# Table look-ups for 512 samples at a time in a recommendation tower, with nine row buffers

### Which function is being tuned?

```python
e = jnp.stack([tbl_0[ids[:, 0]], ..., tbl_25[ids[:, 25]]], axis=1)      # (2048, 26, 128)
sd = jnp.einsum('bfd,bd->bf', e, dense)
ss = jnp.einsum('bfd,bgd->bfg', e, e)
iu, ju = jnp.triu_indices(26, k=1)
z = jnp.concatenate([dense, sd, ss[:, iu, ju]], axis=1)
h = jnp.concatenate([z, dense], axis=1)                                  # (2048, 607)
h = jnp.maximum(h @ W_top1 + b_top1, 0.0)                                # 512
h = jnp.maximum(h @ W_top2 + b_top2, 0.0)                                # 256
y = h @ W_top3
```

### What was edited?

The ten tables on chip are looked up for 512 samples at once, every second round's worth. A one-hot tile holds half a table's rows for 512 samples (125 x 4 x 512), so that a look-up is two halves of eight matmuls with 512 columns, into a whole PSUM bank. The vectors of the later 256 samples wait in `staged`, and for tables 0 to 4 those of the earlier 256 too, until `vecs` is free; ScalarE then copies them over, several tables in one instruction (`place_first`, `place_second`). Round 0 looks up all ten tables for rounds 0 and 1. After it, look-ups of the 512 samples to come are spread over two rounds, three tables at the start of each and two between the grams. Round 7 has none.

Around it: row buffers 12 -> 9; the tables land raw in space of their own, without waiting for a staging area; the ids of the first 512 samples are spread over the partitions by TensorE (a matmul with a column of the identity) instead of a broadcast DMA; the turns of round 0 lie between its look-ups; in the last round the PE does layer 2, turns, and the first two gram units before layer 1 of round 6; SyncE issues all reads of dots.

```diff
-ROW_BUFFERS = 12
-STAGINGS = 3
+ROW_BUFFERS = 9
...
-        onehot_space = sb("onehot", [P, ONEHOTS, M, NS], fp32r)
+        onehot_space = sb("onehot", [P, ONEHOTS, MH, WIDE], fp32r)
...
+        staged = sb("staged", [D, 15, NS])
...
-        look_ps = [ps(f"look_ps{b}", [P, NS]) for b in range(2)]
+        look_ps = [ps(f"look_ps{b}", [P, WIDE]) for b in range(2)]
...
+        def tables_ahead(i):
+
+            d, tables = ((i + 1) // 2, (2, 3, 4)) if i % 2 else (i // 2, (7, 8, 9))
+            return d, tables if i and d < DOUBLES else ()
+
+        def tables_between(i):
+
+            d, tables = ((i + 1) // 2, (5, 6)) if i % 2 else (i // 2 + 1, (0, 1))
+            return d, tables if d < DOUBLES else ()
...
+            def take(d, x):
+
+                act.wait_ge(looked_up, 2 * (d * X + x + 1))
+                if d:
+                    act.wait_ge(chip_placed, (2 * d - 1) * X + (2 if x < 2 else EARLY if x < EARLY else X))
+                bank = look_ps[x % 2]
+                if d == 0 or x >= EARLY:
+                    copy(vecs[:, :, G + 1 + x], bank[:, 0:NS]).then_inc(chip_placed, 1)
+                    copy(second_of(x), bank[:, NS:]).then_inc(looked_moved, 1)
+                else:
+                    copy(staged[:, 2 * x:2 * x + 2].rearrange("d a s -> d (a s)"), bank[:]).then_inc(looked_moved, 1)
+
+            def place_first(d):
+                act.wait_ge(looked_moved, d * X + EARLY)
+                copy(vecs[:, :, G + 1:G + 1 + EARLY].rearrange("d s x -> d x s"),
+                     staged[:, 0:2 * EARLY:2]).then_inc(chip_placed, EARLY)
+
+            def place_second(d, tables):
+                act.wait_ge(looked_moved, (d + 1) * X)
+                x, n = tables[0], len(tables)
+                at, step = (EARLY + x, 1) if x >= EARLY else (2 * x + 1, 2)
+                copy(vecs[:, :, G + 1 + x:G + 1 + x + n].rearrange("d s x -> d x s"),
+                     staged[:, at:at + (n - 1) * step + 1:step]).then_inc(chip_placed, n)
...
+                nc.vector.tensor_tensor(onehot[:, n % ONEHOTS], ids.unsqueeze(1).to_broadcast([TP, MH, WIDE]),
+                                        rows_at.unsqueeze(2).to_broadcast([TP, MH, WIDE]), ALU.is_equal).then_inc(onehot_ready, 1)
...
+            def look_up(d, x, half):
...
+                for m in range(half * MH, (half + 1) * MH):
                     for part in (table_hi, table_lo):
-                        last = nc.tensor.matmul(look_ps[x % 2][:], part[:, x, m, :], onehot[:, x % ONEHOTS, m, :],
+                        last = nc.tensor.matmul(look_ps[x % 2][:], part[:, x, m, :], onehot[:, n % ONEHOTS, m % MH, :],
                                                 start=(m == 0 and part is table_hi), stop=(m == M - 1 and part is table_lo))
...
+            spread_ids(0)
+            spread_ids(1)
+            for x in range(X):
+                look_up(0, x, 0)
+                look_up(0, x, 1)
+                if x + 2 < X:
+                    spread_ids(x + 2)
+                if 1 <= x <= FILLS:
+                    turn(0, x - 1)
+            gram(0, 0, 0)
+            look_up(1, 0, 0)
+            gram(0, 0, 1)
+            gram(0, 1, 0)
+            look_up(1, 0, 1)
+            gram(0, 1, 1)
+            gram(0, 2, 0)
+            look_up(1, 1, 0)
+            gram(0, 2, 1)
+            gram(0, 3, 0)
+            look_up(1, 1, 1)
+            gram(0, 3, 1)
+
+            for i in range(1, LAST):
+                d, (a, b, c) = tables_ahead(i)
                 if i >= 2:
                     layer2(i - 2, 0)
-                look_up(i, 2)
-                look_up(i, 3)
+                look_up(d, a, 0)
                 turn(i, 0)
+                look_up(d, a, 1)
...
+                d, tables = tables_between(i)
                 for u in (2, 3):
                     for half in (0, 1):
-                        if i + 1 < PAIRS:
-                            look_up(i + 1, u - 2, (half * M // 2, (half + 1) * M // 2))
+                        for x in tables[u - 2:u - 1]:
+                            look_up(d, x, half)
                         gram(i, u, half)
+
+
+            layer2(LAST - 2, 0)
+            turn(LAST, 0)
+            layer2(LAST - 2, 1)
+            turn(LAST, 1)
+            turn(LAST, 2)
+            turn(LAST, 3)
+            layer3(LAST - 2)
+            for u in (0, 1):
+                gram(LAST, u, 0)
+                gram(LAST, u, 1)
+            turn(LAST, 4)
+            turn(LAST, 5)
             layer1(LAST - 1, 0)
...
```

More of the change, by code:

```diff
@@ L59, in dlrm_tower @@
     assert all(table[f].shape[0] == TR for f in ON_CHIP) and TP * M == TR
-    BATCHES = X // IDS_BATCH
+    WIDE = 2 * NS
+    DOUBLES = PAIRS // 2
+    MH = M // 2
+    assert ONEHOTS == 2 and X == 10
     with ExitStack() as ctx:
@@ L84, in dlrm_tower @@
         dots_lo = sb("dots_lo", [P, KT, NS], fp32r)
-        h1_hi = sb("h1_hi", [P, C1, NS], fp32r)
-        h1_lo = dots_lo
+        h1_hi, h1_lo = dots_hi, dots_lo
+        late = [onehot_space[:, n].rearrange("p m (a s) -> p (m a) s", a=2) for n in range(ONEHOTS)]
+        late_lo = [slots[:, 0:C1] for slots in late]
+        late_hi = [slots[:, C1:2 * C1] for slots in late]
         h2 = sb("h2", [P, C2, NS])
-        mixed = sb("mixed", [P, NS])
+        mixed = h2[:, 0]
         ones = sb("ones", [P, 1])
@@ L110, in dlrm_tower @@
         scratch = [nc.dram_tensor(f"bounce{b}", (P, V * GS), fp32, kind="Internal").ap() for b in range(2)]
[L113 to L118, removed]
+        raw = [table_raw[:, x] for x in range(X)]
         w1 = [w1_raw[:, k] for k in range(KT)] + [dots[:, 0:2].rearrange("p k s -> p (k s)")]
@@ L125, in dlrm_tower @@
         rows_landed = [sem(f"rows_landed{r}") for r in range(ROW_BUFFERS)]
+        ids_first_landed = sem("ids_first_landed")
+        ids_first_ready = sem("ids_first_ready")
+        ids_spread = sem("ids_spread")
         ids_wide_landed = [sem(f"ids_wide_landed{r}") for r in range(IDS_BUFFERS)]
-        table_landed = [sem(f"table_landed{a}") for a in range(STAGINGS)]
+        table_landed = [sem(f"table_landed{x}") for x in range(X)]
         table_hi_ready = sem("table_hi_ready")
@@ L399, in relu2 @@
                 nc.scalar.activation(by_samples(h2[:, m, :]), by_dots(mlp_ps[m][:, 0, :]), ACT.Relu,
                                      bias=bias2[:, m:m + 1]).then_inc(h2_ready, 1)
[L402 to L424, removed]
+            for x in range(3):
+                prepare_table(x)
@@ new lines, in _, with second_half_of_512 @@
+            for x in range(X):
+                if x + 3 < X:
+                    prepare_table(x + 3)
+                take(0, x)
+                if 1 <= x <= FILLS:
+                    turn(0, x - 1)
+                if x == FILLS:
+                    place_dense(0)
+            act.wait_ge(w1_summed, 1)
+            for k in (KT - 1, 0, 1, 2):
+                copy(w1_hi[:, k], w1[k]).then_inc(w1_hi_ready, 1)
+            copy(w2_hi[:], w2_raw[:]).then_inc(w2_hi_ready, 1)
+            def second_half_of_512(i):
+                d = i // 2
+                to_come, tables = tables_ahead(i)
+                act.wait_ge(gram_ready, i * UNITS)
+                place_second(d, (0, 1))
+                if to_come < DOUBLES:
+                    take(to_come, 0)
+                    take(to_come, 1)
+                if i >= 2:
+                    relu2(i - 2, 0)
+                place_second(d, (2, 3, 4))
+                turn(i, 0)
+                for x in tables[0:1]:
+                    take(to_come, x)
+                if i >= 2:
+                    relu2(i - 2, 1)
+                turn(i, 1)
+                place_second(d, (5, 6, 7, 8, 9))
+                for x in tables[1:2]:
+                    take(to_come, x)
+                place_dense(i)
+                turn(i, 2)
+                if i < LAST:
+                    split(i - 1)
+                turn(i, 3)
+                for x in tables[2:3]:
+                    take(to_come, x)
+                turn(i, 4)
@@ new lines, in first_half_of_512 @@
+            def first_half_of_512(i):
+                d, tables = tables_ahead(i)
+                act.wait_ge(gram_ready, i * UNITS)
+                take(d, 5)
+                relu2(i - 2, 0)
+                turn(i, 0)
+                take(d, 6)
+                relu2(i - 2, 1)
+                place_first(d)
+                take(d, tables[0])
+                turn(i, 1)
+                place_dense(i)
+                take(d, tables[1])
+                turn(i, 2)
+                split(i - 1)
+                turn(i, 3)
+                take(d, tables[2])
+                turn(i, 4)
@@ L425, in _ @@
+            for i in range(1, PAIRS):
+                if i % 2:
+                    second_half_of_512(i)
+                else:
+                    first_half_of_512(i)
                 turn(i, 5)
-                if 0 < i < LAST:
-                    relu1(i - 1, 0)
+                if i == LAST:
```

(105 more changed lines are left out.)

261 lines of the change are left out of this document (106 added, 155 removed).

### What does the profiler show before the change?

The page is one execution under the profiler, slowest core; times in us unless marked ns, Lnnn a source line. Parts: engine busy times, 40 slices in busy tenths (PEclk is TensorE's granted clock), DMA queues, the critical chain, the costliest instruction groups (busy, mean ns, idle before and its releaser), DMA issues.

```text
span 577.5 us, 13744 instructions
## 1 busy us (share of the span) xinstructions
PE 405.8 (70%) x6256; PEld 363.7 (63%) x6256; DVE 243.4 (42%) x195; ACT 168.1 (29%) x217; POOL 256.0 (44%) x270
## 2 busy tenths in 40 slices
PE   2742621577757896569947799478874799799985
PEld 2742610366645796459945698367863688689875
DVE  4651810028710386006840089003770058548422
ACT  2330500123420154112522136011441124425612
POOL 6777476432753247440673426542465405500020
PEclk9876755569956799677976699676996689899999
DMA  8983431114421064112651156210542124403020
GB/s 191 242 213 112 87 95 50 28 30 122 108 60 28 22 146 103 48 28 78 113 97 29 33 116 105 65 33 22 147 99 54 28 78 104 92 3 106 3 83 7
DMA packets 39796, 46.33 MB, mean 80 GB/s; under 512 B 20607, under 2 KB 32602, under 8 KB 39740
## 3 DMA queue, kind: packets, MB, share of 16 engines
q1 hardware_dynamic: 25188, 27.29, 19.6%
q0 software_dynamic: 8416, 16.88, 12.4%
q10 hardware_dynamic: 6136, 1.30, 1.1%
HBM read 38.36 MB, written 7.09 MB: 79 GB/s over the span
## 4 chain that ended last, share of the span: by engine, by line
PE 59%; issue 21%; DVE 5%; another core or an unknown queue 4%; DMA 4%; ACT 3%; ACTq 1%; SPq 1%; DVEq 0%
PE look_ps L616 25%; PE gram_ps L643 14%; PE mlp_ps L662 10%; PE turn_ps L627 6%; DVE onehot L473 4%; PE mlp_ps L676 3%; ACT vecs L354 2%; DMA rows<-in_tbl 1%; DMA dots<-in_dense_t 1%; DMA bounce<-products 1%; SPq L308 1%; ACTq L444 1%; ACTq L384 1%; ACT table_hi L354 1%
## 5 line engine op out<-in xcount | busy, mean ns | idle before, releaser
L328 POOL DMA_INDIRECT rows<-in_tbl,ids_sb x256 | 251.0, 980 | 248.1 <-PE turn_ps L627 168.9
L616 PE MATMUL look_ps<-onehot,table_hi 125*128 125x256 f32 x640 | 180.1, 314 | 49.5 <-DVE onehot L473 27.6
L473 DVE TENSOR_TENSOR onehot<-ids_wide,row_ps 125x2048 fp32r<-125x2048 int32 x80 | 180.9, 2283 | 55.9 <-PE look_ps L616 32.9
L616 PE MATMUL look_ps<-onehot,table_lo 125*128 125x256 f32 x640 | 172.2, 302 | 0.1
L616 PEld LDWEIGHTS look_ps<-onehot,table_hi 125*128 125x128 f32 x640 | 134.5, 210 | 58.4 <-issue 50.6
L643 PE MATMUL gram_ps<-vecs 128*27 128x27 f32 x4096 | 87.5, 206 | 105.4 <-issue 101.6
L643 PEld LDWEIGHTS gram_ps<-vecs 128*27 128x27 f32 x4096 | 64.0, 117 | 131.3 <-issue 124.2
L616 PEld LDWEIGHTS look_ps<-onehot,table_lo 125*128 125x128 f32 x640 | 135.2, 211 | 1.8 <-issue 1.8
L354 ACT ACTIVATE vecs<-turn_ps 128x512 f32<-128x512 f32 x64 | 79.3, 1240 | 183.5 <-PE turn_ps L627 166.3
L486 DVE COPY products<-gram_ps 128x432 f32<-128x432 f32 x32 | 19.4, 605 | 247.6 <-remote 130.5
L354 ACT ACTIVATE vecs<-look_ps 128x256 f32<-128x256 f32 x80 | 54.6, 705 | 172.0 <-PE gram_ps L643 75.8
(11 more groups left out here) (70 smaller groups left out, 173.2 us busy)
## 6 DMA issues: line engine op xcount, KB each, us to landing
ids_wide<-in_ids_t SPq DMA_DIRECT2D x40, 256.0 KB
bounce<-products SPq DMA_DIRECT2D x7, 864.0 KB, 3.8
rows<-in_tbl,ids_sb POOLq DMA_INDIRECT x256
rows<-in_tbl SPq DMA_DIRECT2D x6, 448.0 KB
products<-in_tbl SPq DMA_DIRECT2D x4, 448.0 KB
dots<-bounce SPq DMA_DIRECT2D x42, 26.0 KB
dots<-bounce ACTq DMA_DIRECT2D x42, 26.0 KB
dots<-in_dense_t SPq DMA_DIRECT2D x8, 128.0 KB
```

What stands on the lines that cost most here:

```text
L328: nc.gpsimd.indirect_dma_start(out=rows[:, buffer, at, :], out_offset=None, in_=table[f], in_offset=bass.IndirectOffsetOnAxis(ap=ids_sb[:, ...
L473: nc.vector.tensor_tensor(onehot[:, x % ONEHOTS], ids_wide[0:TP, w % IDS_BUFFERS, x % IDS_BATCH, :].unsqueeze(1).to_broadcast([TP, M, NS]) ...
L616: last = nc.tensor.matmul(look_ps[x % 2][:], part[:, x, m, :], onehot[:, x % ONEHOTS, m, :], start=(m == 0 and part is table_hi), stop=(m ...
```

### How fast was the old version?

| what | value |
|---|---|
| median of 3 runs | 577.72 us (577.52 to 579.51) |
| profiled execution: its time / its span | 579.32 us / 577.5 us |
| busy: PE, DVE, ACT, POOL | 405.8, 243.4, 168.1, 256.0 us |
| chain that ended last: PE / issue / DVE / DMA / ACT | 59% / 21% / 5% / 4% / 3% |
| PE look_ps, both parts of a table | 1280 matmuls of 256 columns |
| PE gram_ps | 4096 matmuls; 105.4 us idle ahead of them, 101.6 of it "issue" |
| mean granted TensorE clock | 0.807 |

### What was predicted before the run?

TensorE was taken to carry the kernel, half its loss not arithmetic but gathers starving its instruction supply. Terms of minus 25, minus 25, plus 14 and minus 10 made minus 46, with plus 4 for ScalarE: 536 us, range 516 to 558.

### Faster or slower?

Change in run time: +1.8%.

The kernel after takes 587.35 us (median of 10 executions, 584.52 to 590.54) against 577.18 us for the kernel before on the same chip: a ratio of 1.0176, with a 95% interval of 1.0146 to 1.0205. It is slower by about 10 us, where 41 us less had been forecast. The executions of one kernel fall into two states a little apart; each ratio in this document compares the faster state of both kernels, so that it can differ slightly from the quotient of the medians.

What follows compares the result with a forecast made beforehand.

Steps and rivals of the forecast that it cites:

- plus 14 us in round 6: Round 6: with nine row buffers this round gathers too, plus 14 us.
- plus 4 us for congestion on ScalarE: ScalarE: extra copies out of the waiting area cause some congestion, plus 4 us.
- where the work lies: Whole kernel: wide look-ups save nearly no column time, some 8 us over 640 pairs; placement of work is what counts.
- step on rounds 1 to 5: Rounds 1 to 5: 11 instead of 15 us of look-ups ahead of the gram, gathers end about 5 us earlier; minus 25.
- step on round 0: Round 0: VectorE-bound, look-ups end near 74 us, gathers at 88 instead of 103, gram at 108 instead of 133; minus 25.
- long look-ups hide it: TensorE: gathers starve its instruction supply; long look-up matmuls hide this, short gram matmuls cannot.
- reading of the busier window: Kernel before, 120 to 140 us: 341 gram matmuls beside 3 gathers, against 14 beside 16 gathers between 80 and 100 us.
- step on round 7: Round 7: no look-ups, minus 10 us, the rest being uncovered wait.
- uncovered wait for the dots of round 6: Round 7: the rest, beyond the minus 10 us for having no look-ups, is waiting for these dots.
- gathers starve the gram: Gram: gathers starve TensorE's instruction supply; a round with gathers takes 68.3 us, the sixth, with few left, 47.8 us.
- rival that named about 590 us: ScalarE's wide copies cost 5 us in seven rounds, gram starved as before, round 6 pays 14: about 590 us; slower 0.04.

### Why was the prediction wrong?

Forecast were 536 us: minus 25 us in round 0, minus 25 us in rounds 1 to 5, plus 14 us in round 6, minus 10 us in round 7, and plus 4 us for congestion on ScalarE. The range of 516 to 558 us did not hold the 587.35 us.

**The main cause: the look-ups for 512 samples at a time gave almost none of the gain that was to pay for the rest.** Up to the end of round 5 the kernel gained 7.0 us (9.3 up to round 2, less 2.3 in rounds 2 to 5) where 50 us had been forecast. Against them stand 13.9 us in round 6, which had been foreseen, and about 11 us for the new order of the last round, which had not. Each of these two costs is larger than the 10 us by which the kernel is slower. With the order of the last round alone put back, the kernel took 0.9969 (0.992 to 1.0018) of the kernel before instead of 1.0176; with twelve of round 6's 28 gathers left out, 0.990.

**The step on rounds 1 to 5 (minus 25 us) failed: it booked as a gain what had only moved.** Eleven instead of 15 us of look-ups ahead of the gram was read as a gain; but the work had gone to behind the first half of the gram, where two tables take 7.3 instead of 3.8 us. In round 4 turn 5 comes 33.7 us after the start of the round instead of 36.0, and the rest of the round takes 34.6 instead of 31.7 us. Rounds 2 to 5 took 273.0 instead of 270.7 us. With the gathers after the first chunks left out of both kernels, these rounds take 159.7 us in the kernel after and 160.1 us in the kernel before. A wide look-up matmul of 0.230 us does the work of two narrow ones of 0.120 us: 0.010 us are saved, 6.4 us over all 640. The prediction had said as much (0.226 instead of 0.240 us, some 8 us in all), and then booked 50 us for where the work lies.

**The step on round 0 (minus 25 us) failed: up to round 2 the kernel was 9 us faster.** The look-ups of round 0 were forecast to end near 74 us. With the gathers held to four chunks ahead they do: the first gram starts at 70.9 us. With nine chunks ahead it starts at 104.7 us (72.3 us in the kernel before), because all engines stand still for long stretches while gathers are under way beside the look-ups. In the timeline of the kernel after, VectorE, ScalarE and GpSimd go on together at the end of such a stretch; in brackets is the idle time before, and "remote" is a releaser that the profile cannot name:

```profile
60.02 0.95 POOL L341 DMA_INDIRECT rows<-in_tbl,ids_sb  x1 [0.30 <-issue]
65.23 4.49 DVE L542 TENSOR_TENSOR onehot<-mlp_ps,row_id 125x2048 fp32r<-125x2048 f32 x2 [21.16 <-remote]
65.25 0.68 ACT L366 ACTIVATE vecs<-look_ps 128x256 f32<-128x256 f32 x1 [7.19 <-remote]
65.59 0.94 POOL L341 DMA_INDIRECT rows<-in_tbl,ids_sb  x1 [4.62 <-remote]
```

What the look-ups lost, the gram of round 0 won back: it ran with its gathers over, from 104.7 to 122.1 us, where that of the kernel before took from 72.3 to 131.4 us. The gathers are paid beside the one or beside the other; with four chunks ahead they fell into the gram again, and round 2 began only 2 us sooner. The prediction had read this effect off the gram alone ("long look-ups hide it") and did not apply it to the start, although the chain of the kernel before shows 18 us of an unknown queue between 36 and 58 us (start us, us, what):

```profile
36.08 5.33 another core or an unknown queue
...
44.92 12.73 another core or an unknown queue
```

(Its reading of the busier window was also too high: of the 341 matmuls between 120 and 140 us, 259 are of the gram. Against 14 that changes nothing.)

The forecast for the start also left out that look-ups were moved into it. Without later gathers the kernel after reaches round 2 19 us later than the kernel before (151.1 against 132.1 us), and an estimate from the matmul counts gives 20 us: 272 wide ones at 0.230 us against 352 narrow ones at 0.120 us.

**The step on round 7 (minus 10 us) failed by the order of that round: it became 5.3 us longer.** From the start of round 7 to the end the kernel with the old order took 52.6 us instead of 63.8 us; the kernel before on the same chip took 58.2 us, so that the missing look-ups do give 5.6 us. The prediction called the rest "uncovered wait for the dots of round 6". The new order makes that wait itself: the dots of round 6 are there by about 540 us and are split at 551.69 us, behind the copy of a turn that stands behind 256 gram matmuls, half the gram of the round. TensorE waits for the split itself for 2.30 us only. The larger part shows in TensorE's own pace, with the gram in two long runs and layer 1 between them: up to the last gram the same 624 matmuls leave TensorE idle for 15.7 instead of 7.3 us, at a granted clock of 0.62 instead of 0.84. Which of the changed places on the three engines costs how much was not tried apart.

**Round 6 was right:** plus 14 us forecast, 13.9 measured, and 43.4 instead of 61.0 us when the last three chunks are left out. It is not a verdict on nine buffers as such: in the kernel before, gathering nine chunks ahead instead of twelve costs the same 14 us in round 6, and the kernel takes 0.9927 of its time in all.

**That gathers starve the gram was right, and larger than thought.** Without its gathers after the twelfth chunk the kernel before takes 391.29 instead of about 571 us; a round falls from 68 to 40 us.

**The rival that named about 590 us came near the measured time partly by luck.** Two of its three parts held: the gathers starve the gram as long as before, and round 6 pays its 14 us. The third, ScalarE's long copies holding up turns by 5 us in each of seven rounds, did not: in one place alone does TensorE wait for a turn's copy behind a long copy out of the waiting area for over 1.3 us (3.39 us in the last round, and 3.38 us there with the old order too); its waits for banks that ScalarE had to copy out come to 3.3 us in the whole kernel.

Open stays by which path a gather holds up the other engines; what part of the loss in round 6 twelve real buffers in the kernel after would give back; and whether the old order of the last round together with twelve buffers would make it faster than the kernel before. None of this was tried.

### What carries over to other kernels?

Work moved from one side of a bound to the other is not removed; count both sides. When the order of a stage is changed, follow the data that the end hangs on through every in-order engine queue, and look at what the order puts next to each other: here the new order of the last round, with its gram in two uninterrupted halves, took 11 us more than the old one, with the gram laid between the matmuls of layer 1: twice what the missing look-ups gave. And where one engine's activity slows the others, ask of each stage how much of it runs beside, at the start too.

### What did the runs show of the hardware?

- 208 gathers left out (GpSimd's indirect DMAs of 128 rows, one each 1.25 us) made a kernel of 571 us one of 391 us, 0.86 us per gather, though GpSimd was busy for 44% of the kernel's span. In the worst stretches TensorE gets 13 or 14 small matmuls through in 20 us, with the granted clock at 0.50, which is 1.2 GHz; VectorE and ScalarE stop as well (VectorE for up to 21.16 us). But nine gathers in 10 us also ran beside a VectorE that was busy all the time (60 to 70 us with four chunks ahead), so that their rate alone does not decide it. The Trainium skill, DMA: Bandwidth & Descriptors, section SWDGE vs HWDGE vs iDMA, says that GpSimd writes the descriptors of such DMAs to rings in SBUF; no run here shows whether these rings have to do with it.
- Without gathers too, a run of gram matmuls stops now and then. At the end of round 6 of the kernel after, whose last gather is issued at 513.96 us:

```profile
518.83 1.24 PE L741 MATMUL gram_ps<-vecs 128*27 128x27 f32 x125 [0.47 <-ACT vecs L366]
521.93 1.71 PE L741 MATMUL gram_ps<-vecs 128*27 128x27 f32 x128 [1.87 <-issue]
525.66 0.30 PE L741 MATMUL gram_ps<-vecs 128*27 128x27 f32 x3 [2.02 <-issue]
```

  128 matmuls with their weight loads are 256 instructions. The page has 44 packets of the instruction queue, and TensorE's 11272 instructions over 44 are 256 each. An inference from these two counts, which no run tested: such a short run ends before the next packet is there, at about 2 us each. With the later gathers left out the same place shows gaps of 1.47 and 2.44 us.
- The twelve matmuls of layer 2 took 1.56 us at the start of round 6 and 2.86 us at the start of round 7, after a stretch full of such gaps. The Trainium skill, TensorE: Matmul & The Clock Gate, Part 1, says that the clock follows how busy the array has been; the traces agree, with 0.99 granted in the last stretch of the kernel before and 0.71 in that of the kernel after, and with 0.84 and 0.62 for the same 624 matmuls with 7.3 and 15.7 us of idle time between them.
